# A two-layer recurrent block: the second layer's norm, its distances and its first chunks rearranged

### What is the reference?

```python
# x: (4, 1024, 128); both layers are x = x + attention(norm(x)) * silu(ffn(norm(x)))
xn = layernorm(x)
s = causal_attention(xn)                        # layer 1: softmax over (1024, 1024) for each of 4 batches
g = silu(expert_ffn_top1(xn))                   # 8 experts, relu squared
x = x + s * g
xn = layernorm(x)
# layer 2, "attention": 16 heads, 4 points; only rows 0 to 13 of a batch can be sampled (MAX_LEN = 14)
value = xn @ W_value + b_value
off, aw = xn @ W_off + b_off, softmax(xn @ W_attn + b_attn)      # over the 4 points
#   a point at (x, y) takes row r with weight relu(1 - |x|) * relu(1 - |y - r|)
s = (sum over points of aw * sampled value) @ W_out @ W_proj + biases
# layer 2, ffn: top 2 of 8 LoRA experts on one shared ffn
scores = softmax(xn @ gate_w.T + gate_b); val_sum = top2(scores).sum()
g = silu(val_sum * sum over the chosen e of (relu(xn @ wi.T + bi + (xn @ A[e].T) @ B[e].T) @ wo.T + bo))
x = x + s * g
```

### What was edited?

VectorE normalises the second layer's rows with `normalise`, inside `point_weights`, in place of ScalarE's four activations from `shift`. ScalarE's last distance part is cut at row 12: rows 8 to 11 stay ahead of `chosenT_out`, rows 12 and 13 go behind `ff_tanhs`, and `hats(c, k, 2)` goes behind `xT_out`. Statistics, norm, turn, projection, token parts and choices of chunk 0 are put into turns 3 to 6 of the last attention batch, the turn of chunk 1's rows goes ahead of `chosen_turn(0)`, and in chunk 0 VectorE's part of the weights goes behind `hidden_sum` and TensorE's `sums_turn` behind `feed_out`.

```diff
@@ -359,6 +358,10 @@
+        def value_bank(b):
+            return bank[0] if isinstance(b, int) and b == 0 else bank[4]
         ATT1 = BATCH - 1
@@ -718,26 +721,16 @@
-            def mixed_norm(c):
-                if not isinstance(c, int) or c:
-                    act.wait_ge(xn2_turned, c)
-                act.wait_ge(shift_ready, c + 1)
-                for t in range(GROUP):
-                    ins = act.activation(xn2[:, t, :], token_tile(x_tok, GROUP * c + t), ACT.Identity,
-                                         bias=shift[:, t:t + 1], scale=rstd[0][:, t:t + 1])
-                ins.then_inc(xn2_ready, 1)
             def xT_out(c, k):
...
-            attention(ATT1, False, {5: lambda: mixed_norm(0), 6: lambda: xT_out(0, 0)})
-            def distances(c, k, part):
-                first, last = ROW_PARTS[part]
+            attention(ATT1, False, {5: lambda: xT_out(0, 0)})
+            def distances(c, k, part, rows=None):
+                first, last = rows or ROW_PARTS[part]
                 if part == 0:
@@ -745,7 +738,8 @@
                     ins = act.activation(sample_rows(k, r, r + 1), y_tok, ACT.Abs, bias=const("row_of")[:, r:r + 1])
-                ins.then_inc(abs_ready, 1)
+                if last == ROW_PARTS[part][1]:
+                    ins.then_inc(abs_ready, 1)
@@ -810,13 +804,11 @@
                 c = 2 * b + k
-                if first:
-                    xT_out(c + 1, 1 - k)
-                hats(c, k, 2)
                 if k == 0 and not first:
...
                     xT_out(c + 1, 1 - k)
+                hats(c, k, 2)
                 relu1(c)
@@ -827,22 +819,23 @@
                 if last < 2:
-                    distances(c + 1, 1 - k, 2)
+                    distances(c + 1, 1 - k, 2, (8, 12))
                     chosenT_out(c + 1)
                 ff_tanhs(c, k)
-                if last < 1:
-                    mixed_norm(c + 2)
+                if last < 2:
+                    distances(c + 1, 1 - k, 2, (12, ROWS))
...
             gate_exps(0)
-            act.wait_ge(bias_rows_ready, 1)
             distances(0, 0, 0)
             point_exps(0)
+            hats(0, 0, 0)
+            hats(0, 0, 1)
+            xT_out(1, 1)
             chosenT_out(0)
-            hats(0, 0, 0)
+            act.wait_ge(bias_rows_ready, 1)
             row_values_out(0)
-            mixed_norm(1)
-            hats(0, 0, 1)
+            act.wait_ge(s_kept, 1 + TILES)
             distances(0, 0, 2)
@@ -947,9 +940,9 @@
                         prob_turn(b + (p + 1) // BT, (p + 1) % BT)
-                    mix(b, p)
                     if p in beside:
                         beside[p]()
+                    mix(b, p)
@@ -1037,8 +1030,10 @@
                 pe.wait_ge(xn2_ready, c + 1)
-                if not isinstance(c, int) or c:
+                if not isinstance(c, int) or c > 1:
                     pe.wait_ge(lora21T_ready, c)
+                elif c:
+                    pe.wait_ge(probT_ready, 1 + TILES)
                 else:
@@ -1048,8 +1043,6 @@
             pe.wait_ge(y_kept, 2 + SLOTS)
-            attention(ATT1, False, {7: lambda: xn_turn(0)}, begun=True)
@@ -1068,9 +1061,11 @@
                     pe.wait_ge(lora1T_ready, c)
+                else:
+                    pe.wait_ge(probT_ready, 1 + TILES - 1)
                 pe.matmul(bank[5], loraA_sb[:, :], xT[k], start=True, stop=True).then_inc(lora_done, 1)
                 if k == 0:
-                    pe.matmul(bank[4][:, 0:ROWS], w_value_sb[:, :], xT[k][:, 0:ROWS], start=True, stop=True).then_inc(values_done, 1)
+                    pe.matmul(value_bank(b)[:, 0:ROWS], w_value_sb[:, :], xT[k][:, 0:ROWS], start=True, stop=True).then_inc(values_done, 1)
@@ -1105,6 +1100,8 @@
                         pe.wait_ge(y_ready, c + 1)
+                    if f == 0 and first:
+                        pe.wait_ge(rows_ready, 1)
                     if f == 2 and not first:
@@ -1156,7 +1153,7 @@
                     feed_in(b, k, blocks=blocks[:-2])
-                if not last:
+                if not last and not first:
                     xn_turn(c + 1)
@@ -1164,10 +1161,12 @@
                 feed_second(c)
-                sums_turn(b, k, last)
+                if not first:
+                    sums_turn(b, k, last)
                 feed_out(c)
...
                     feed_in(b, 1, blocks=FEED[0:2])
+                    sums_turn(b, k, last)
                 if not last:
@@ -1176,13 +1175,15 @@
-            project(0, 0)
-            feed_in(0, 0, first=True, blocks=(3, 0, 2, 1))
+            attention(ATT1, False, {5: lambda: xn_turn(0), 6: lambda: project(0, 0)}, begun=True)
+            feed_in(0, 0, first=True, blocks=(3, 2, 1, 0))
+            xn_turn(1)
             pe.wait_ge(s_kept, 1 + TILES)
...
             pe.wait_ge(bo2_parts_ready, 1)
+            pe.wait_ge(xT_ready, 2)
             lora_masks(0, 0)
@@ -1395,20 +1396,15 @@
-            def mixed_shift(c):
+            def mixed_norm(c):
                 if not isinstance(c, int) or c:
-                    dve.wait_ge(xn2_ready, c)
+                    dve.wait_ge(xn2_turned, c)
                 dve.wait_ge(rstd_ready, GROUPS + c + 1)
-                dve.scalar_tensor_tensor(shift[:, :], mv[0][:, :, 0], -1.0, rstd[0][:, :], ALU.mult, ALU.mult).then_inc(shift_ready, 1)
-            attention(ATT1, False, {5: lambda: mixed_stats(0), 6: lambda: mixed_shift(0)})
-            dve.memset(hidden[96:P, 0:C], 1.0)
-            dve.tensor_scalar(score[1][96:P, C // 2:C // 2 + D], row_bias[96:P, N_ROWS:N_ROWS + D], const("bias_row")[96:P, :], None,
-                              ALU.mult).then_inc(bias_rows_ready, 1)
+                normalise(x_tile(c), xn2, 0, GROUP).then_inc(xn2_ready, 1)
@@ -1464,17 +1460,19 @@
                     dve.wait_ge(values_done, b + 1)
-                    steps.link(dve.tensor_scalar(values[:, :], bank[4][:, 0:ROWS], b_value_col, None, ALU.add))
+                    steps.link(dve.tensor_scalar(values[:, :], value_bank(b)[:, 0:ROWS], b_value_col, None, ALU.add))
                     dve.tensor_tensor(rows_w2.rearrange("p (r h) -> p r h", h=HEADS), over(const("head_of"), ROWS),
...
-            def point_weights(c):
+            def point_weights(c, norm=True):
...
                 steps.link(dve.tensor_tensor(aw, aw, hat_x, ALU.mult))
+                if norm:
+                    mixed_norm(c + 1)
                 if not isinstance(c, int) or c:
@@ -1520,24 +1518,33 @@
                 lora_parts(c)
-                sample_weights(c, k)
+                if not first:
+                    sample_weights(c, k)
                 if last < 2:
...
                 hidden_sum(c)
+                if first:
+                    sample_weights(c, k)
                 if last < 2:
...
                 if last < 2:
-                    point_weights(c + 1)
-                if last < 1:
-                    mixed_shift(c + 2)
-            token_parts(0, 0)
-            choices(0, 0)
-            mixed_stats(1)
-            point_weights(0)
-            mixed_shift(1)
+                    point_weights(c + 1, norm=last < 1)
+            def first_points():
+                mixed_stats(1)
+                token_parts(0, 0)
+            attention(ATT1, False, {3: lambda: mixed_stats(0), 4: lambda: mixed_norm(0), 5: first_points, 6: lambda: choices(0, 0)})
+            mixed_norm(1)
+            dve.memset(hidden[96:P, 0:C], 1.0)
+            dve.tensor_scalar(score[1][96:P, C // 2:C // 2 + D], row_bias[96:P, N_ROWS:N_ROWS + D], const("bias_row")[96:P, :], None,
+                              ALU.mult).then_inc(bias_rows_ready, 1)
+            point_weights(0, norm=False)
             chunk(0, 0, first=True)
```

More of the change, by code:

```diff
@@ L202, in build @@
         rstd = [sb(f"rstd{u}", [P, GROUP]) for u in range(2)]
-        shift = sb("shift", [P, GROUP])
         xn_stage = [sb(f"xn_stage{u}", [P, GROUP, D]) for u in range(2)]
```

### What does the profiler show before the change?

One profiled execution on the slowest core, in us unless ns is written; L12 is line 12 of the kernel. 1 busy time (PEld: TensorE's weight loads), 2 busy tenths in 40 slices (PEclk: granted clock), 3 DMA queues, 4 the chain that ended last, 5 costly groups with the idle time before them and its releaser, 6 DMA issues.

```text
span 437.5 us, 8705 instructions
## 1 busy us (share of the span) xinstructions
PE 375.2 (86%) x2209; PEld 282.0 (64%) x2210; DVE 288.9 (66%) x882; ACT 267.7 (61%) x602; POOL 224.8 (51%) x233
## 2 busy tenths in 40 slices
PE   0759988999899999999857489798989898999995
PEld 0647766777689999998546147465655556574744
DVE  2766788878645565555873567786858585868561
ACT  1686565767623443343543859596977969595942
POOL 1451302777626666657320462746576776746450
PEclk9999999999989999999996869999999999999999
DMA  8894030111146666661700000000000000000001
GB/s 262 311 175 42 1 97 13 49 43 48 46 118 174 179 195 196 184 190 60 202 4 1 1 0 1 1 24 0 28 0 25 0 24 0 24 0 1 25 10 38
DMA packets 33161, 30.54 MB, mean 70 GB/s; under 512 B 3073, under 2 KB 26370, under 8 KB 33010
## 3 DMA queue, kind: packets, MB, share of 16 engines
q1 hardware_dynamic: 28992, 22.15, 20.2%
q0 software_dynamic: 2272, 4.67, 3.1%
q10 hardware_dynamic: 1874, 3.45, 2.1%
HBM read 20.93 MB, written 9.34 MB: 69 GB/s over the span
## 4 chain that ended last, share of the span: by engine, by line
PE 41%; ACT 20%; DVE 12%; issue 10%; POOL 9%; DMA 6%; SPq 1%; DVEq 0%; ACTq 0%; POOLq 0%
PE psum L996 8%; POOL xs_sorted L484 8%; PE psum L1004 8%; PE psum L1119 6%; ACT xn_tok L747 5%; ACT v_tok L747 4%; DMA x_tok<-in_x 4%; PE psum L1066 3%; PE psum L1114 3%; PE psum L937 2%; ACT probT L804 2%; PE psum L1071 2%; DVE score L1307 1%; PE psum L913 1%; DMA g_rows<-ys,row_token 1%
## 5 line engine op out<-in xcount | busy, mean ns | idle before, releaser
L501 POOL DMA_INDIRECT g_rows<-ys,row_token x39 | 41.3, 1060 | 25.1 <-issue 10.7
L484 POOL DMA_INDIRECT xs_sorted<-xn_tok,slot x32 | 35.4, 1107 | 34.5 <-DVE slot L1294 25.0
L666 ACT ACTIVATE score<-score,nmax 128x1024 f32<-128x1024 f32 (+7 forms) x32 | 24.8, 774 | 32.6 <-DVE nmax L1308 32.5
L996 PE MATMUL psum<-xsT,g_all 128*128 128x128 f32 x312 | 44.0, 286 | 0.0
L795 ACT ACTIVATE projT_sb<-psum,cols 128x512 f32<-128x512 f32 x32 | 22.0, 687 | 35.7 <-PE psum L1119 35.7
L1004 PE MATMUL psum<-projT_sb,hT 128*128 x312 | 43.3, 282 | 0.1
L937 PE MATMUL psum<-v_tok,probT 128*128 (+1 forms) x288 | 39.3, 283 | 4.7 <-ACT probT L671 4.3
L996 PEld LDWEIGHTS psum<-xsT,g_all 128*128 128x128 f32 x312 | 39.3, 198 | 1.6 <-issue 1.1
L937 PEld LDWEIGHTS psum<-v_tok,probT 128*128 128x128 f32 x288 | 35.3, 195 | 7.4 <-issue 5.3
L709 ACT ACTIVATE xnT_stage<-psum 128x128 f32<-128x128 f32 x39 | 10.8, 277 | 47.1 <-PE psum L1004 47.1
L1004 PEld LDWEIGHTS psum<-projT_sb,hT 128*128 128x128 f32 x312 | 37.8, 191 | 1.2 <-issue 0.5
(11 more groups left out here) (204 smaller groups left out, 919.8 us busy)
## 6 DMA issues: line engine op xcount, KB each, us to landing
g_all<-in_fc SPq DMA_DIRECT2D x39, 256.0 KB, 3.0
xs_sorted<-zeros SPq DMA_DIRECT2D x1, 2515.5 KB, 18.4
xs<-xs_sorted SPq DMA_DIRECT2D x39, 64.5 KB, 2.4
x_tok<-in_x SPq DMA_DIRECT2D x4, 512.0 KB, 11.3
projT_sb<-in_projT ACTq DMA_DIRECT2D x1, 2048.0 KB, 10.8
g_all<-g_rows SPq DMA_DIRECT2D x8, 256.0 KB, 5.2
out<-probT SPq DMA_DIRECT2D x4, 256.0 KB, 2.3
out<-score SPq DMA_DIRECT2D x4, 256.0 KB, 2.2
```

The lines of the kernel that those rows point to most:

```text
L484: pool.indirect_dma_start(out=xs_dram, out_offset=bass.IndirectOffsetOnAxis(ap=slot[:, i:i + 1], axis=0), in_=xn_tok[:, i, :], in_offset=N ...
L501: pool.indirect_dma_start(out=g_dram, out_offset=bass.IndirectOffsetOnAxis(ap=row_token[u][:, :], axis=0), in_=ys[u][:, :], in_offset=None ...
L996: ins = pe.matmul(tile_of(bank[2 + u % 2], k), tile_of(fc_stage[u], k), xsT[u % 2][:, :], start=True, stop=True)
```

### What were the times without the change?

| | before |
|---|---|
| median of 3 runs | 438.14 us (437.37 to 438.16) |
| profiled execution, its own time | 439.29 us |
| its span in the profile | 437.5 us |
| mean granted TensorE clock | 0.975 |
| PE busy | 375.2 us (86%) |
| DVE busy | 288.9 us (66%) |
| ACT busy | 267.7 us (61%) |
| POOL busy | 224.8 us (51%) |

### What happened to the run time?

The edit saved 3.3% of the run time.

| | before | after |
|---|---|---|
| median | 438.15 us (437.37 to 439.65, 4 runs) | 424.68 us (423.78 to 425.94, 4 runs) |
| ratio to before | | 0.967, 95% interval 0.9625 to 0.9715 |
| profiled execution, its own time | 439.29 us | 423.78 us |
| its span | 437.5 us | 421.9 us |
| mean granted TensorE clock | 0.975 | 0.986 |

A forecast was written before the change was run, and what follows sets the result against it. The bound was taken to be the second layer's way into its first chunk and its loop through all engines. From 438.1 us, 9 (12 less 3 given back) and 4 for the loop gave 425 us, range 420 to 431.

The forecast's parts named there:

- way in: Stretch up to chunk 0's first LoRA matmul in the second layer: forecast 12 us earlier, at about 245 to 247 us.
- the loop: Second layer's repeating cycle through all engines, once per chunk: forecast 0.6 us less for each of seven turns, 4 us.
- The bound: Before chunk 0's first LoRA matmul: ScalarE does its whole chunk 0 list before copying turned rows; second projection only at 253.65.
- Given back in chunk 0: VectorE's weights for rows 8 to 13 go behind the hidden sum, so chunk 0's sums arrive some 3 us late.
- The turn: One period of the second layer's loop: two distance tiles leave ScalarE's stretch before the tanh, forecast 0.6 us shorter.
- Just in time: In the loop, the next distances were counted to still find their input despite VectorE's pair sum moving back nearly 2 us.
- The norm on ScalarE lay in slack: In the loop, the norm's 1.65 us on ScalarE was claimed to lie in slack.
- The strongest way to the other side: Stalled last attention batch, distances and hidden sum over 1 us late each turn: 441 us; slower given 0.04.
- The sum: Whole kernel: 438.1 - 9 - 4 = 425 us, from the net gain before and in chunk 0 and the loop's gain.

### Why was the prediction right?

The main cause of the 13.5 us is the way into the second layer's first chunk. The first LoRA matmul of chunk 0 started at 258.18 us before and at 241.94 after; 2.9 us of that is scatter between the two profiles and 13.3 us the change's (12.2 against a kernel whose way in is that of before). The larger part, 7.5 us, is the new order of ScalarE's and VectorE's lists, above all that chunk 1's turned rows are copied ahead of what only chunk 0 needs; the merging with the last attention batch brings 4.7. By the medians: with the loop's part of the change alone (cut distances, later hats and VectorE's norm from chunk 2 on) the kernel took 433.65 us (438.5 before), with the new order of the lists as well 428.05, and with the merging, the full change, 424.68. Chunk 0 takes back about 4 us of the way in, so that the three parts are worth 4.9, 5.6 and 3.4 us in the end.

1. **The bound was seen rightly.** The prediction said that ScalarE made its whole list for chunk 0 before it copied chunk 1's turned rows, and so held the second projection. With that copy alone put back at the end of the list the kernel took 430.94 us, 6.3 more than with the change. That is more than the distances in front of the copy are worth (2.49 us), because TensorE's masks for chunk 0 wait for the copy as well, and because the idle TensorE loses its clock (granted 0.57 in the 4 us behind it).

2. **The way in: 12 us forecast, 12 to 13 measured** (16.2 in the two profiles, less 1.7 by which layer 1 itself was ahead and 1.2 by which GpSimd held VectorE up longer in the profile of before). The times set down for the steps came in the right order: chunk 0's rows copied at 228.7 (measured 227.1), points at 231 (229.9), gate's exponential at 233 (231.3), second copy done by 240.6 (238.5), first LoRA matmul 245 to 247 (241.9). Counted like the profile of before (2.9 us later), the first four are 0.8 to 1.8 us later than forecast and the last, at 244.8, just ahead of it: the second projection ran almost wholly at the upper clock, in 1.6 us in place of 3.03 before.

3. **Given back in chunk 0: 3 us forecast, 4.0 measured. The late sums came; that the order causes them did not hold, and TensorE's clock was left out.** The prediction said that VectorE's weights for rows 8 to 13, put behind the hidden sum, make the sums some 3 us late. ScalarE copied the sums 11.65 us behind chunk 0's first LoRA matmul before and 14.34 after, 2.7 us later, and idled 3.00 us for them. But with that order undone the copy was as late (14.43 us), chunk 0 was not shorter but longer (28.7 us against 27.8) and the kernel took 427.07 us. What makes the sums late in either order is that the weighting of the points now falls into chunk 0. Before, the points' weights were ready at 246.2 us, 12 us ahead of the first LoRA matmul, and GpSimd was through its parts (254.3) before that matmul began. Now they are ready at 239.9, 2 us ahead, and GpSimd is through its parts at 246.9, 5 us behind that matmul's start. With the old order and that work cut to one row in each part the copy of the sums was back at 11.25 us and chunk 0 fell from 28.7 to 26.0 us. The rest of the 4.0 us is TensorE's clock: in the kernel after TensorE idles 3.47 us for VectorE and starts again at

```profile
263.50:268.90 5.40, 5.36 (x17) 3.61 (x18) 2.16 (x1) 1.97 (x2) 5.24 (x4) 0.68 0.01 3
```

   a granted clock of 0.68, in which one half of the feed-in takes 3.14 us in place of the 1.88 of before, and the stretch up to chunk 1's first LoRA matmul 6.2 us in place of 4.5. So the 4.0 us are 2.7 of late sums and 1.7 of clock, less 0.4 that the two later distances save. Whether the 1.7 us belong to the change is open: with the loop's part alone that stretch took 6.2 us too, and with chunk 0's order undone 4.5.

4. **The turn: 0.6 us forecast, 0.7 measured** (23.44 to 22.75; 0.80 with the loop's part alone). Two distances (0.89 us) leave ScalarE's stretch between the sums and the tanh. The count was too high: seven turns were counted, but only the five from chunk 1 to chunk 6 got shorter. Chunk 0's turn was bound by other work. From chunk 6 to 7 it was 19.29 us before and 19.26 after, because TensorE there waits 0.9 us for VectorE's hidden sum; with the norm of chunks 2 to 7 back on ScalarE it waits 0.25 us and the stretch is 18.54 us. So the loop brought 3.4 us in the profiles where 4 were forecast. "Just in time" was right for the next distances: VectorE's sum ended at 342.80 and they started at 342.97. In one of the five turns, of 23.1 us, VectorE was late: its weighting took 2.24 us (1.76 to 1.95 in the other four), the sum ended at 297.40, and ScalarE waited 0.3 us for it.

5. **"The norm on ScalarE lay in slack" is true of the kernel before and not of the kernel after.** With the norm of chunks 2 to 7 put back on ScalarE, behind the two distances, TensorE waited for it in all five turns, 0.3 to 0.4 us longer than after, the mean turn was 22.99 us, and the kernel took 426.16 us. Cutting the distances used up the slack. By the traces the norm on VectorE saves 1.2 us in the five turns and costs 0.7 from chunk 6 to 7; the medians differ by 1.5 us, with intervals that overlap.

6. **The strongest way to the other side did not come,** though its mechanism is there. Inside the attention batch VectorE's norm took 2.79 us for four instructions (1.11 elsewhere) while GpSimd was mixing the next rows, and the last mask, its exponential and the first projection stand behind those 1.7 us. That was a tax on a gain of 12 to 13 us, not its end. The hidden sum started 1.1 us later against the first LoRA matmul in the turn that was read, and held up nothing there: TensorE's ffn output behind it ended at 350.24, and ScalarE came to it only at 352.44. In chunk 6 it did cost something, the 0.9 us of point 4.

The sum came out at 425 against 424.7, and part of that closeness is luck: chunk 0 took back 1 us more than forecast and the loop gave 0.6 less, the way in up to 1.3 more. By the traces that makes 12.7 us (13.3 - 4.0 + 3.4), by the medians 13.5; the difference is of the size by which runs of one kernel scatter here (437.37 to 439.65 before, 423.78 to 425.94 after).

### What carries over to other kernels?

When one engine's list runs ahead for the next chunk, put the copy that another engine's projection waits for ahead of everything that only the present chunk needs; here 3.9 us in such a place became 6.3, since other work waited for the same copy and the idle TensorE fell to the lower clock. A stage that starts sooner gives some of its gain back in its first chunk, where the side work that used to be done in the gap now meets the main work: look at what was finished before the first main matmul, and when. And slack is used once: two moves that each fit into it alone may not fit together.

### What did the runs show of the hardware?

- TensorE's granted clock fell around some of its gaps and not around others of the same length. In the kernel before it was 0.50 over a gap of 4.90 us and over the projection behind it, whose 8 matmuls took 3.03 us, and 1.52 us in an undisturbed turn. In chunk 0 the gap ahead of the turn of chunk 2's rows was 2.03 us in three kernels: the half of the feed-in behind it took 1.88 us in one (chunk 0's order undone) and 2.82 and 2.85 us in the others (the loop's part alone; the weights cut). The Trainium skill, "TensorE: Matmul & The Clock Gate" (What's actually happening), says that the default state is throttled and activity releases it. This case's rows agree in that matmuls of the same shape run at two speeds a factor of 2 apart, and these slower ones stand behind gaps. The price of a gap at which the clock falls is therefore its own length plus half the time of the work behind it until the clock is back: 1.2 us of 2.7 in the second projection of the kernel with the late copy.
- VectorE and GpSimd hold each other up. In the kernel after VectorE's line lies across both of GpSimd's:

```profile
220.32 1.28 POOL L529 TENSOR_TENSOR xnT_stage<-g_all,s_tok 128x512 f32<-128x512 f32 x1
...
220.75 2.79 DVE L1219 TENSOR_SCALAR xn_stage<-x_tok,mv,rstd 128x128 f32<-128x128 f32 x4
...
221.68 1.26 POOL L535 TENSOR_TENSOR x_tok<-x_tok,xnT_stage 128x512 f32<-128x512 f32 x1
```

  VectorE's four norms took 2.79 us beside GpSimd's product and sum and 1.11 us where GpSimd was idle; in the old order of chunk 0 it was GpSimd's product that took 3.86 us in place of 2.35. The Trainium skill, "SBUF — State Buffer" (SBUF: two separate sides), calls the port pair that the two share an exclusive lock, held for a whole instruction. The rows agree: in the kernel before a mask instruction of 0.28 us that started 0.14 us behind a GpSimd product of 1.27 us took 1.28 us and ended 0.15 us behind that product. Which instruction held the pair when isn't shown by any row.
- The same code ahead of the change reached its first attention store between 207.9 and 209.6 us in eight profiles, and from there to the fourth store it took 8.5 to 9.8 us, by where GpSimd's mixing met VectorE's masks. A comparison of two single profiles carries both scatters. Counting from the last mark ahead of the change takes both out; counting from an earlier one asks for a look, in both profiles, at every instruction that took more than its usual time.
